# The second attention of a vision tower with its stages in another order on every engine

## The edit

On TensorE the second highway product goes behind the keys' projection and the transpose of the normed tile, and the gram product goes from before the logits to behind the values' projection; its first wait is now for x2, and that for aT stands ahead of its last matmul. The gram's turn in the banks moves from U1 to WD, behind x0's transpose, and the attended values' turn in MM goes. On ScalarE the keys' copy goes from the head of the list to just ahead of the second highway's activations, with a lag smaller by one. On GpSimd the keys' mask goes to the head, and the root for x0 to the third place. On VectorE the fifth moments become a stage of their own behind the first blend, x0's scaling goes behind the second blend, and the gate's scores and maxima go to the end.

```diff
     USERS = {
-        "U1": [("highway1", 1, "gate1_done"), ("x4", 3, "x4T_copied"), ("n", 7, "tT_copied"), ("gram", 1, "gm_done"),
-               ("q", 3, "q_copied")],
-        "MM": [("x2", 2, "x2_copied"), ("highway2", 1, "gate2_done"), ("pv", 5, "on_done"), ("y", 2, "h3_done"),
-               ("o", 5, "oT_copied_")],
+        "U1": [("highway1", 1, "gate1_done"), ("x4", 3, "x4T_copied"), ("n", 7, "tT_copied"), ("q", 3, "q_copied")],
+        "MM": [("x2", 2, "x2_copied"), ("highway2", 1, "gate2_done"), ("y", 2, "h3_done"), ("o", 5, "oT_copied_")],
         "WD": [("out", 6, "y5_done"), ("gather", 2, "att_copied"), ("gates", 2, "rz_copied"),
-               ("x0", 0, "x0T_copied")],
+               ("x0", 0, "x0T_copied"), ("gram", 1, "gm_done")],
...
         pipeline(pool, [
-            (differ(2, relu2, x1T, mix2, "x2_done"), 3), (keys, 5), (root(5, ve5, rstd5, "nb_done"), 8),
-            (root(4, ve4, rstd4, "x4_done"), 4), (differ(1, relu1, x0T, mix1, "x1_done"), 2), (add_bo, 5),
-            (root(0, ve0, rstd0, "x0_done"), 0)],
+            (keys, 5), (differ(2, relu2, x1T, mix2, "x2_done"), 3), (root(0, ve0, rstd0, "x0_done"), 1),
+            (root(5, ve5, rstd5, "nb_done"), 8), (root(4, ve4, rstd4, "x4_done"), 4),
+            (differ(1, relu1, x0T, mix1, "x1_done"), 2), (add_bo, 5)],
...
         def attend(t):
             done(pe, "pT_copied_", t)
             done(pe, "v_copied", t)
-            bank_read(pe, "pv", t)
...
         def gram(t):
-            done(pe, "aT_done", t)
+            done(pe, "x2_done", t)
             bank_read(pe, "gram", t)
...
             nc.tensor.matmul(out, x2T[t.par][:, :], col("a1").broadcast_to([P, G]), start=False, stop=False)
+            done(pe, "aT_done", t)
             nc.tensor.matmul(out, aT[t.par][:, :], x2T[t.par][:, :], start=False, stop=True)\
...
         pipeline(pe, [
...
-            (turn("x4", x4, "x4_done", "x4T_done"), 3), (gather, 2), (highway(1, x1T, "x1_done"), 1),
-            (project_turned("k", "Wk", "k_done"), 3), (turn("n", nb, "nb_done", "nT_done"), 7), (gates, 2),
-            (attend, 5), (gram, 1), (logits, 7), (turn("x0", x0, "x0_done", "x0T_done"), 0),
+            (turn("x4", x4, "x4_done", "x4T_done"), 3), (gather, 2), (project_turned("k", "Wk", "k_done"), 3),
+            (turn("n", nb, "nb_done", "nT_done"), 7), (highway(1, x1T, "x1_done"), 1), (gates, 2),
+            (attend, 5), (logits, 7), (turn("x0", x0, "x0_done", "x0T_done"), 0),
             (turn("y", yT, "yT_done", "y_done", P), 2), (project_turned("q", "Wq", "q_done_"), 3),
-            (project("v", x4T, "Wv", "x4T_copied", "v_done"), 4), (turn_o, 5), (turn_probs, 4)],
+            (project("v", x4T, "Wv", "x4T_copied", "v_done"), 4), (gram, 1), (turn_o, 5), (turn_probs, 4)],
...
         pipeline(act, [
-            (copy(kS, AT["k"][:, 0:G], "k_done", "kb_done", "k_copied", bias=col("bk1")), 3), (gates, 2),
+            (gates, 2),
             (exponentials, 4), (copy(x0T, AT["x0"][:, 0:G], "x0T_done", "yT_done", "x0T_copied"), 0), (gate_exp, 1),
...
             (copy(attT, AT["gather"][:, 0:G], "att_done", "rz_done", "att_copied"), 1),
+            (copy(kS, AT["k"][:, 0:G], "k_done", "kb_done", "k_copied", bias=col("bk1")), 2),
             (highway(1, relu2, gate2, "x2_done"), 0),
...
             nc.vector.tensor_tensor(y5[t.par][:, :], AT["out"][0:G, 0:P], xb_all[:, t.n, :], ALU.add).then_inc(s["y5_done"], 1)
+
+        def fifth_moments(t):
             moments(5, y5[t.par][:, :], stats5, mv5, ve5)(t)
...
         pipeline(dve, [
...
-            (blend(1, mix1, gate1, mixb1), 2), (highway(1, x0T, mixb1, x1T, "hw2_done"), 2), (first_moments, 0),
-            (maxima, 5), (scale(x0, lambda t: h_all[:, t.n, :], 0, mv0, rstd0, "x0T_done", "x0_done"), 0),
-            (blend(2, mix2, gate2, mixb2), 2), (highway(2, x1T, mixb2, x2T, "gram_done", "x2t_done"), 2), (weigh, 2),
-            (first_part, 3), (mix, 3), (reciprocals, 6), (divide, 6), (gate_scores, 2), (keep_logits, 8),
-            (gate_maxima, 2), (third_residual, 3)],
+            (blend(1, mix1, gate1, mixb1), 2), (highway(1, x0T, mixb1, x1T, "hw2_done"), 2), (fifth_moments, 7),
+            (first_moments, 0), (maxima, 5), (blend(2, mix2, gate2, mixb2), 2),
+            (highway(2, x1T, mixb2, x2T, "gram_done", "x2t_done"), 2),
+            (scale(x0, lambda t: h_all[:, t.n, :], 0, mv0, rstd0, "x0T_done", "x0_done"), 0), (weigh, 2),
+            (first_part, 3), (mix, 3), (reciprocals, 6), (divide, 6), (keep_logits, 8),
+            (third_residual, 3), (gate_scores, 2), (gate_maxima, 2)],
```

## What the kernel has to compute

```python
def _L1_attn_ref(inputs, tW, tb, cW, cb, aW, ab, frW, frb, ffW, ffb):
    x = inputs
    for i in range(tW.shape[0]):
        t = jax.nn.relu(x @ tW[i] + tb[i])
        c = jax.nn.sigmoid(x @ cW[i] + cb[i])
        x = t * c + x * (1.0 - c)
    ...
    s3 = jnp.einsum('bid,bjd->bij', x * w3, x)
    A = jax.nn.relu(s1[:, :, None] + s2[:, None, :] + s3 + ab[0])
    att = jnp.einsum('bij,bjd->bid', jax.nn.softmax(A, axis=-1), x)
    concat = jnp.concatenate([inputs, att], axis=-1)
    z = jax.nn.sigmoid(concat @ ffW + ffb)
    r = jax.nn.sigmoid(concat @ frW + frb)
    return r * inputs + z * z
```

## Where the time went without the edit

| what | value |
|---|---|
| median of 3 runs | 547.06 us (546.34 to 552.25) |
| the profiled execution | 548.08 us, span 546.0 us |
| TensorE matmul busy | 437.9 us (80%) |
| VectorE busy | 312.1 us (57%) |
| ScalarE busy | 301.8 us (55%) |
| GpSimd busy | 188.2 us (34%) |

### Profiler output for the unedited kernel

The page is one execution under the profiler, slowest core; times in us unless marked ns, Lnnn a source line. Parts: engine busy times, 40 slices in busy tenths (PEclk is TensorE's granted clock), DMA queues, the critical chain, the costliest instruction groups (busy, mean ns, idle before and its releaser), DMA issues. The chain is left out here.

```text
span 546.0 us, 12023 instructions
## 1 busy us (share of the span) xinstructions
PE 437.9 (80%) x2926; PEld 335.8 (62%) x2927; DVE 312.1 (57%) x1131; ACT 301.8 (55%) x994; POOL 188.2 (34%) x270
## 2 busy tenths in 40 slices
PE   5797999999996168899999998998999830059993
PEld 5464656556554146678887787787787620059993
DVE  3433546465556446788788788788785351015552
ACT  1443655556574024677777777777786510037772
POOL 1341332333341112333333343343333106714443
PEclk9997999999998555989889889889899755569998
DMA  5364445545442296000000000000000002223331
GB/s 194 125 206 113 157 117 158 137 149 168 113 126 70 58 370 261 11 4 10 19 10 10 12 12 8 12 12 8 13 12 18 14 8 65 90 63 89 97 95 39
DMA packets 45519, 44.42 MB, mean 81 GB/s; under 512 B 22840, under 2 KB 39052, under 8 KB 45040
## 3 DMA queue, kind: packets, MB, share of 16 engines
q1 hardware_dynamic: 43040, 38.41, 23.5%
q0 software_dynamic: 2448, 5.65, 3.2%
HBM read 27.05 MB, written 17.90 MB: 82 GB/s over the span
## 5 line engine op out<-in xcount | busy, mean ns | idle before, releaser
L794 POOL TENSOR_TENSOR rstd<-ve,pow_col 108x1 f32<-108x1 f32 x66 | 37.0, 561 | 120.7 <-DVE ve L1046 120.7
L630 DVE TENSOR_TENSOR s<-bank,bs 128x512 f32<-128x512 f32 x18 | 12.4, 691 | 60.3 <-PE bank L383 33.5
L373 PE MATMUL bank<-w,patch 128*128 128x128 f32 x216 | 33.1, 310 | 15.2 <-DMA patch<-patches 11.7
L959 ACT ACTIVATE ex<-bank,less 108x108 f32<-108x108 f32 x176 | 44.6, 363 | 0.4 <-DVE less L1170 0.4
L480 ACT ACTIVATE ex<-s,less 128x64 f32<-128x64 f32 x144 | 36.3, 334 | 11.6 <-DVE less L635 11.2
L968 ACT ACTIVATE relu<-bank,cols 128x108 f32<-128x108 f32 x44 | 15.5, 351 | 45.8 <-PE bank L836 45.8
L554 POOL TENSOR_TENSOR kb<-kS,w 128x1024 f32<-128x1024 f32 x18 | 34.2, 1902 | 16.9 <-ACT kS L512 16.9
L383 PE MATMUL bank<-kb,qu 128*64 128x512 f32 x72 | 39.7, 634 | 0.0
L373 PEld LDWEIGHTS bank<-w,patch 128*128 128x128 f32 x216 | 29.6, 217 | 16.4 <-DMA patch<-patches 11.4
L449 PE MATMUL bank<-pb,qv 128*128 128x508 f32 x72 | 37.9, 624 | 0.0
L896 PE MATMUL bank<-v,pT 108*108 108x17 f32 x352 | 36.8, 248 | 0.4 <-ACT pT L984 0.4
(11 more groups left out here) (201 smaller groups left out, 1235.5 us busy)
## 6 DMA issues: line engine op xcount, KB each, us to landing
bd_dram<-bd SPq DMA_DIRECT2D x18, 508.0 KB, 4.0
patch<-patches SPq DMA_DIRECT2D x18, 384.0 KB, 3.5
bs<-bd_dram SPq DMA_DIRECT2D x36, 128.0 KB, 3.0
sorted_dram<-empty SPq DMA_DIRECT2D x1, 3225.0 KB, 15.2
W_sb<-W SPq DMA_DIRECT2D x1, 2064.0 KB, 17.8
W_sb<-W SPq DMA_DIRECT2D x1, 2048.0 KB, 21.8
rest<-sorted_dram SPq DMA_DIRECT2D x25, 65.0 KB, 1.8
nt<-sorted_dram SPq DMA_DIRECT2D x25, 64.0 KB
```

The lines of the kernel that those rows point to most:

```text
L373: mm = nc.tensor.matmul(AT["embed"][:, 0:P], patch[t.par][:, c * P:(c + 1) * P], W("tok", c * P, (c + 1) * P), start=(c == 0), stop=(c == ...
L794: nc.gpsimd.tensor_tensor(rstd[t.par][:, :], ve[t.par][:, :], pow_col[0:G, :], ALU.pow)\
L959: e = nc.scalar.activation(ex[t.par][:, h, :], S[0:G, h // HALF, (h % HALF) * G:(h % HALF + 1) * G], ACT.Exp, bias=less[t.par][:, h:h + 1])
```

## On the chip

New time over old: 1.0268, so slower.

The change made the kernel slower. Its median is 564.14 us (undisturbed runs 559.2 to 564.34) against 546.70 us before, a ratio of 1.0268 (95% interval 1.0217 to 1.0319). The profiled execution took 563.95 us, with a span of 561.8 us. In some executions the chip was disturbed by a lower clock and the time was longer; ratios leave those out, and where a median holds some, the text gives the undisturbed times beside it.

A forecast was written before the change was run, and what follows sets the result against it. The step was taken as set by chains crossing in-order engines; ScalarE's +1.4 - 0.6 - 0.2 = +0.6 us a step, taken as 0.55, gave +12 us over 22 groups: 559 us, between 545 and 571.

The forecast's parts named there:

- the late gram product: Gram on TensorE, moved behind the values' projection into x0T's bank: starts only after ScalarE's x0T copy; gram to exponential 1.51 us.
- ScalarE's wait before the gate's exponential: ScalarE, after the x0T copy: stands still about 1.5 us a step, where it waited 0.09; +1.4 in the sum.
- The forecast's other half: ScalarE's copy of q, behind the exponential, also holds the bank of the next highway product; no size of its own.
- What comes back from older waits: ScalarE's two highway waits: 0.86 us shrinks to about 0.25, 0.79 to about 0.6; -0.6 and -0.2 a step.
- The sum: ScalarE, per step: +1.4 - 0.6 - 0.2 = +0.6 us, taken as 0.55; +12 us over 22 groups.
- an allowance for throttled stretches: Where TensorE is throttled, other waits hide some of the loss: +0.6 us a step is taken as 0.55.
- ScalarE's order: ScalarE in program order: the exponential needing the gram comes next after x0T's copy, q's copy behind it; about 1.5 us still.
- The relief of VectorE: VectorE: fifth moments leave the first blend's path, key mask runs away from the 0.86 us blend; both shorten its chain.
- the way to a faster kernel, 540 us: Rival: VectorE and TensorE mostly set the step, ScalarE's wait is absorbed, 0.3 us a step saved; over 1% faster: 0.2.

## Review

### Why the prediction was right

The forecast was 559 us, between 545 and 571, and 564.14 us was measured. Its direction and its main mechanism were right.

- **The main cause is the late gram product.** The change makes it behind the values' projection, in the bank of x0's transpose, and has its readers, the gate's scores and maxima, at the end of VectorE's list. With this part alone put back, the kernel took 550.05 us, a ratio of 1.0018 to the kernel before, where the whole change has 1.0268, and ScalarE's wait before the gate's exponential fell from 41.6 us in all to 1.5. With this part alone put into the kernel before, the ratio was 1.0498.
- **ScalarE's wait before the gate's exponential** was forecast to grow by 1.4 us a step. It grew from 1.8 us in all to 41.6, over 22 groups by 1.81 us a step. This was the mis-sized term: 1.62 us were measured in steps where TensorE's granted clock was 1.00, and 1.96 to 2.51 us in seven steps at a lower one; the gram's three products on TensorE lie inside the wait. The forecast's other half, that q's copy behind the exponential holds the bank of the next first highway product, was seen too: TensorE waited 8.4 us in all for it, 12 times.
- **What comes back from older waits** was forecast as 0.8 us a step, 0.6 at the first highway product and 0.2 at the second, with the keys' copy made in the rest of that wait. Measured for the highways and the keys' copy together: 45.8 us before, 20.7 and 7.5 us after, which is 0.80 us a step. The two parts, added up from the rows of the timelines, are 0.59 and 0.22, so the forecast had each of them right.
- **The sum** was +0.55 us a step after an allowance for throttled stretches; measured was +0.82 (9.95 to 10.77 us). ScalarE's rows add up to that: +1.81, -0.80, and -0.18 that was not forecast, from the copies of x0T, x4T, o and q (27.9 to 23.9 us in all). The allowance was that a throttled step loses less, and the few steps at like clock fit it: 0.59 us at 1.00, 0.39 near 0.84. From one copy of x0T to the next, the nine steps of the changed kernel at a granted clock of 1.00 took 10.14 us on average and the five of the kernel before 9.55; three at 0.84 to 0.85 took 11.10, and four of before at 0.82 to 0.85 took 10.71. What the allowance left out is that the changed kernel was throttled more deeply in places: four of its steps ran at 0.73 to 0.75 and took 12.17 to 12.60 us, while the kernel before has no step under 0.80 past 226 us. Why the clock fell that far is open.
- **That ScalarE's order is how the harm is done** was implied, with q's copy and its bank behind the exponential. This was only half of it. With the exponential moved behind the copies of q, v and o, its wait fell from 41.6 to 10.8 us, and the times, 558.72 and 565.67 us, are those of the change (559.2 to 564.34). The waits went to o's copy (3.9 to 20.4 us), the highways (20.7 to 26.3) and x4's copy (7.4 to 12.7). In a throttled step TensorE's queue was as late, with the gram, o's transpose, the probabilities' transposes and the next highway product one after the other once x0T has been copied. In a step at a granted clock of 1.00, 0.85 us came back up to the first highway's activation and 0.70 us was lost behind it, where TensorE waited 0.42 us for the gate's probabilities. So other chains of nearly the same length start at that copy. This is read from two steps; no run shortened these chains.
- **The relief of VectorE** was seen: the blend beside the key mask went from 0.86 to 0.27 us, 14.7 to 6.0 us over the groups. It was the basis of the way to a faster kernel, 540 us. With the gram put back this relief stays and the time is still that of before. In the kernel with the gram put back, TensorE is busy 28.30 of 30 us between 320 and 350 us at a granted clock of 0.89, where the kernel before has 27.31 us at 0.95 in the same stretch. All ten executions of that kernel had a mean granted clock of 0.834 to 0.845, the 13 of the kernel before beside them 0.851 to 0.862. That TensorE and its clock took the gain is read from these rows and was not tried.

The product's place, its bank and its readers' place hang together. With TensorE's place and bank undone but the readers left late, the kernel took 602.11 us: q's projection waited 34.0 us in all for the bank to be read. With the readers ahead of the third residual but the gram left late, it took 602.08 us: o's transpose then waited 18.8 us in all for the bank of y. Both also had a lower granted clock, 0.79 to 0.81 as against 0.85 to 0.87 for the change, so these waits are not the whole of the further loss.

### What to carry to other kernels

In a pipeline of engines that each keep to a fixed order, move a product only together with its readers and its turn in a shared bank, and look up in the trace who stands behind the readers in every list: a late reader stops the bank's next user, and that stops all of TensorE (34.0 us of waiting where only the product was put back early). Work that fills a gap on one engine (here the gram, between the attended values and the logits) is paid for when it is moved behind the event that everything else waits for: the gap comes back as a wait, here 8.9 us in all in which TensorE waits for y's input, where the kernel before had 0.7. When a wait is taken away and the time stays, add up the idle time by what ended it: if the sum is nearly the same (93.7 and 90.6 us here), the waiting has moved, and the timeline shows to which other chain.

### What the runs showed of the hardware

The changed kernel's step varies with TensorE's granted clock. The windows of 30 us after the change (engines' busy us and instruction counts, then granted clock, DMA share and GB/s):

```profile
230.00:260.00 30.00, 25.40 (x202) 20.52 (x202) 22.10 (x85) 21.38 (x79) 10.70 (x20) 1.00 0.03 9
...
290.00:320.00 30.00, 28.60 (x175) 23.05 (x173) 20.12 (x80) 18.62 (x66) 8.59 (x17) 0.75 0.04 10
320.00:350.00 30.00, 28.11 (x190) 23.07 (x188) 20.45 (x78) 19.80 (x72) 10.35 (x19) 0.81 0.03 9
```

The same windows with the gram part undone:

```profile
230.00:260.00 30.00, 28.34 (x199) 23.34 (x198) 21.09 (x83) 22.18 (x79) 10.26 (x20) 0.84 0.03 9
...
320.00:350.00 30.00, 28.30 (x211) 24.11 (x210) 23.24 (x93) 23.01 (x81) 11.17 (x21) 0.89 0.04 11
```

At 1.00, its upper level of 2.4 GHz, the changed kernel's copies of x0T follow each other after 10.06 and 10.15 us (237.69, 247.75, 257.90); between 300 and 324 us after 11.07 and 12.46 us (300.56, 311.63, 324.09). Two single steps of each kernel, cut at these copies, first before and then after the change:

```profile
255.60:264.53 8.93, 8.55 (x71) 7.17 (x70) 8.09 (x32) 7.44 (x29) 3.87 (x7) 1.00 0.06 15
264.53:275.54 11.01, 10.17 (x71) 8.60 (x70) 8.40 (x33) 7.57 (x29) 3.93 (x7) 0.85 0.04 11
...
257.90:268.05 10.15, 8.87 (x71) 7.15 (x71) 7.84 (x32) 7.51 (x28) 3.79 (x7) 1.00 0.06 13
311.63:324.09 12.46, 12.03 (x72) 9.56 (x72) 8.16 (x32) 7.63 (x29) 3.72 (x7) 0.73 0.03 9
```

Two products of 128x108, in one row of the timeline, took 0.39 us at 343.61, at a granted clock of 1.00, and 0.63 us at 350.88, at 0.50, the lower level of 1.2 GHz. What sets the clock the runs do not tell: the changed kernel held 1.00 with TensorE busy 25.40 of 30 us, and the kernel with only TensorE's half undone had 0.77 with 25.61 of 30 us between 320 and 350 us.
